# Moving the projections' loads into the modulation stage, and issuing two heads of the distance matrix ahead instead of six

### Which function is being tuned?

```python
mod = (_silu(L0_c) @ L0_wmod).reshape(L0_c.shape[0], 6, 1, -1)      # six vectors for each batch
h = _layernorm(x, axis=-1) * (1 + ca) + sa
q, k, v = (heads(h @ W + b) for each of Wq, Wk, Wv)
pos_emb = dist_emb[pos_l - pos_r + M - 1]
rel_q = jnp.einsum('bhld,lrd->bhlr', q, pos_emb)
rel_k = jnp.einsum('bhrd,lrd->bhlr', k, pos_emb)
scores = (jnp.einsum('bhqd,bhkd->bhqk', q, k) + rel_q + rel_k) / 4
ctx = softmax(scores) @ v
x = x + ga * layer_norm_of(ctx @ Wo + bo + h)
x = x + gb * two_of_eight_experts(_layernorm(x) * (1 + cb) + sb)
```

### What was edited?

The tiles x, wqk, wv, bqk and bv are now allocated ahead of modulation and handed to both stages. Modulation's SyncE queue issues the weight loads behind its own five loads, and its GpSimd queue issues x of batches 0 and 1. The vectors (md) get a semaphore of their own: VectorE waits for x alone, GpSimd for md. In attention, SyncE waits for the first copy of k between heads 1 and 2, GpSimd makes two of the four copies before its first subtraction and the others after heads 0 and 2; in later batches the third copy comes after head 16 and not 15.

```diff
-def modulation(nc, ins, mod_d, tab_d):
+def modulation(nc, ins, mod_d, tab_d, first):
+    x, wqk, wv, bqk, bv, x_loaded, w_loaded = first
...
                 sp.dma_start(beta[:], ins["beta"].partition_broadcast(NB)).then_inc(loaded, 16)
+                for i, name in enumerate(("wq", "wk")):
+                    sp.dma_start(wqk[:, i], ins[name].rearrange("(k p) n -> p k n", p=P)).then_inc(w_loaded, 16)
+                    sp.dma_start(bqk[:, i], ins["b" + name[1]]).then_inc(w_loaded, 16)
+                sp.dma_start(wv[:], ins["wv"].rearrange("(k p) n -> p k n", p=P)).then_inc(w_loaded, 16)
+                sp.dma_start(bv[:], ins["bv"].partition_broadcast(P)).then_inc(w_loaded, 16)
                 sp.wait_ge(table_done, 1)
...
+            @block.gpsimd
+            def _(pool):
+                x_v = ins["x"].rearrange("b (t p) e -> b p t e", p=P)
+                for u in range(2):
+                    pool.dma_start(x[:, u], x_v[u]).then_inc(x_loaded[u], 16)
...
 def projections(...):
             @block.sync
             def _(sp):
-                (the six weight loads above)
...
                     later(pool, h_done, b - 1)
-                    pool.dma_start(x[:, u], x_v[b]).then_inc(x_loaded[u], 16)
-                    pool.dma_start(md[:, u], mod_d[b, SA:CA1 + 1, :].partition_broadcast(P)).then_inc(x_loaded[u], 16)
+                    if b >= 2:
+                        pool.dma_start(x[:, u], x_v[b]).then_inc(x_loaded[u], 16)
+                    pool.dma_start(md[:, u], mod_d[b, SA:CA1 + 1, :].partition_broadcast(P)).then_inc(md_loaded[u], 16)
...
                     pool.wait_ge(xn_done, b + 1)
+                    pool.wait_ge(md_loaded[u], 16 * (b // 2 + 1))
...
-                    dve.wait_ge(x_loaded[u], 32 * (b // 2 + 1))
+                    dve.wait_ge(x_loaded[u], 16 * (b // 2 + 1))
...
 def attention(...):
-        K_PLACES, Q_FIRST = (10, 12, 15, 18), 10
+        K_PLACES, Q_FIRST = (10, 12, 16, 18), 10
...
-                for i in range(BG):
+                for i in range(2):
                     copy_k(0, i, 0)
                 for n in range(NH + GH + 2):
                     head(n // U, n % U)
                     for i, place in enumerate(K_PLACES):
                         b = (n - place) // H + 1
-                        if (n - place) % H == 0 and 1 <= b < nb:
+                        if (n - place) % H == 0 and b < nb:
                             copy_k(b, i, 2 * (n + 1))
...
                     for j in range(H):
+                        if H * b + j == 2:
+                            sp.wait_ge(k_copied, 1)
                         load_r(g, H * b + j, j)
```

More of the change, by code:

```diff
@@ L224, in inverse_root, with projections @@
     then(nc.vector.tensor_tensor(y, y, t, ALU.mult))
-def projections(nc, ins, mod_d, tab_d, h_d, n_d, rows_d, v_d, nat, n_stored, early, nb=NB):
+def projections(nc, ins, mod_d, tab_d, h_d, n_d, rows_d, v_d, nat, n_stored, early, first, nb=NB):
     tab, k_early, tab_loaded, k_loaded, k_copied = early
+    x, wqk, wv, bqk, bv, x_loaded, w_loaded = first
     ctx = ExitStack()
@@ L239, in sem @@
             return ctx.enter_context(nc.semaphore(name))
[L241 to L244, removed]
         ident = sb("a_ident", [P, P])
         identb = sb("a_identb", [P, P], BF16)
-        x = sb("a_x", [P, 2, TT, E])
         md = sb("a_mod", [P, 2, 2, E])
@@ L269, in projections @@
         h_stored = [sem(f"a_h_stored{u}") for u in range(2)]
-        w_loaded = sem("a_w_loaded")
         ident_zero = sem("a_ident_zero")
@@ L273, in projections @@
         ident_done = sem("a_ident_done")
-        x_loaded = [sem(f"a_x_loaded{u}") for u in range(2)]
+        md_loaded = [sem(f"a_md_loaded{u}") for u in range(2)]
         root_in = sem("a_root_in")
@@ L309, in _ @@
             def _(sp):
[L310 to L314, removed]
                 def store_nat(g, i):
@@ L1786, in program @@
     r_d = [scratch(f"r{g}_scratch", [NT, P, RPITCH]) for g in range(NG)]
-    modulation(nc, ins, mod_d, tab_d)
     with ExitStack() as ctx:
@@ L1800, in program, with sb @@
         early = tab, k_early, tab_loaded, k_loaded, k_copied
-        projections(nc, ins, mod_d, tab_d, h_d, n_d, rows_d, v_d, nat, n_stored, early)
+        with ExitStack() as inner:
+            def sb(name, shape):
+                return inner.enter_context(nc.sbuf_tensor(name, shape, F32))
+            x_loaded = [inner.enter_context(nc.semaphore(f"ma_x_loaded{u}")) for u in range(2)]
+            w_loaded = inner.enter_context(nc.semaphore("ma_w_loaded"))
+            first = (sb("ma_x", [P, 2, TT, E]), sb("ma_wqk", [P, 2, KC, E]), sb("ma_wv", [P, KC, E]),
+                     sb("ma_bqk", [P, 2, KC]), sb("ma_bv", [P, E]), x_loaded, w_loaded)
+            modulation(nc, ins, mod_d, tab_d, first)
+            projections(nc, ins, mod_d, tab_d, h_d, n_d, rows_d, v_d, nat, n_stored, early, first)
         distances(nc, n_d, r_d, nat, n_stored, early)
```

### What did one profiled run look like?

How to read it: one execution, slowest core, us unless ns; L and a number is a source line. 1 busy time by engine, 2 the same in 40 slices (tenths; PEclk the granted TensorE clock), 3 DMA queues, 4 the chain that set the end, 5 groups by cost and what they waited for, 6 DMA issues and landing times. The chain is left out here.

```text
span 2885.2 us, 53492 instructions
## 1 busy us (share of the span) xinstructions
PE 2521.4 (87%) x19084; PEld 1753.8 (61%) x19084; DVE 2055.5 (71%) x5771; ACT 1627.6 (56%) x2069; POOL 1883.5 (65%) x1535
## 2 busy tenths in 40 slices
PE   3988688788878888599999999999999499999998
PEld 1655477677767777366666666666666355555553
DVE  4767277667767777577777777777777388888885
ACT  1645556566556666277878778788877222222222
POOL 2333356565765564488888888888888356666664
PEclk7999777778778778599999999999999799999999
DMA  3688799999999999999999999999998312222210
GB/s 117 226 296 269 259 401 386 378 400 385 398 393 387 376 404 388 316 328 317 302 313 308 312 310 306 304 306 301 314 301 266 132 68 77 77 77 77 77 48 24
DMA packets 301960, 773.59 MB, mean 268 GB/s; under 512 B 37608, under 2 KB 104496, under 8 KB 258048
## 3 DMA queue, kind: packets, MB, share of 16 engines
q1 hardware_dynamic: 277152, 660.82, 66.6%
q10 hardware_dynamic: 17888, 86.27, 9.2%
q0 software_dynamic: 6656, 23.07, 2.3%
HBM read 417.39 MB, written 352.63 MB: 267 GB/s over the span
## 5 line engine op out<-in xcount | busy, mean ns | idle before, releaser
L952 POOL TENSOR_SCALAR t_neg<-t_neg,t_low 128x512 f32<-128x512 f32 x512 | 793.6, 1563 | 121.5 <-DVE t_low L1153 117.2
L1153 DVE CUSTOM_DVE_ANT_1 t_neg<-t_ps,t_r 128x512 f32<-128x512 f32 x1024 | 667.6, 686 | 250.5 <-issue 245.5
L1215 ACT ACTIVATE t_eT<-t_pt 128x1024 f32<-128x1024 f32 x512 | 524.3, 1024 | 211.6 <-PE t_pt L1072 211.0
L1072 PE MATMUL t_pt<-t_ident,t_neg 128*128 128x128 f32 x4096 | 617.3, 273 | 4.7 <-POOL t_neg L952 4.2
L1072 PEld LDWEIGHTS t_pt<-t_ident,t_neg 128*128 128x128 f32 x4096 | 516.4, 142 | 82.9 <-POOL t_neg L952 5.9
L1537 PE MATMUL e_pX<-e_we,e_h2T 128*128 128x512 f32 x1024 | 455.8, 596 | 14.3 <-DVE e_even L1745 14.3
L1060 PE MATMUL t_ps<-t_kb,t_qa 96*128 96x512 bf16 x1024 | 399.1, 390 | 62.0 <-DVE t_low L1153 37.2
L831 DVE TENSOR_TENSOR d_r<-d_pq,d_r 128x1024 f32<-128x1024 f32 x256 | 299.6, 1219 | 139.0 <-ACT d_r L804 103.8
L1205 ACT ACTIVATE t_neg<-t_neg,t_low 128x512 f32<-128x512 f32 x512 | 369.2, 721 | 46.3 <-DVE t_low L1153 46.3
L831 DVE TENSOR_TENSOR ad_nat<-d_pq,ad_nat 128x1024 f32<-128x1024 f32 x256 | 298.6, 1218 | 121.0 <-ACT ad_nat L804 99.5
L706 POOL COPY ad_nat<-ad_nat 32x2048 f32<-32x2048 f32 (+1 forms) x156 | 294.3, 1886 | 104.6 <-DMA ad_nat<-q_by_place_scratch 98.3
(11 more groups left out here) (156 smaller groups left out, 3269.6 us busy)
## 6 DMA issues: line engine op xcount, KB each, us to landing
t_r<-r_scratch SPq DMA_DIRECT2D x1024, 256.0 KB, 6.5
r_scratch<-d_r SPq DMA_DIRECT2D x128, 1024.0 KB, 9.3
r_scratch<-ad_nat SPq DMA_DIRECT2D x128, 1024.0 KB, 7.0
ad_nat<-q_by_place_scratch ACTq DMA_DIRECT2D x78, 256.0 KB, 6.3
q_rows_scratch<-a_part SPq DMA_DIRECT2D x16, 768.0 KB, 4.7
k_rows_scratch<-a_part SPq DMA_DIRECT2D x16, 768.0 KB, 6.7
q_by_place_scratch<-ad_nat SPq DMA_DIRECT2D x6, 2048.0 KB, 16.8
k_by_place_scratch<-ad_nat SPq DMA_DIRECT2D x6, 2048.0 KB, 19.4
```

Source lines behind the costliest of these rows:

```text
L952: nc.gpsimd.tensor_scalar(neg[:, j % RING, t, :], neg[:, j % RING, t, :], low[:, j % RING, t:t + 1], None, ALU.subtract).then_inc(pool_sub, 1)
L1072: last = nc.tensor.transpose(p_t[t // 2][:, t % 2, c, :], neg[:, j % RING, t, c * P:(c + 1) * P], ident[:])
L1153: nc.vector.tensor_tensor_reduce(out=neg[:, j % RING, t, :].rearrange("p (c r) -> p c r", r=TB), in0=p_s[t % 2][:].rearrange("p (c r) -> p ...
L1215: nc.scalar.activation(to, p_t[half][:], ACT.Exp, scale=(1.0 if half else -1.0)).then_inc(exped, 1)
```

### What were the times without the change?

| | us |
|---|---|
| median of 3 runs | 2890.61 (2886.45 to 2895.83) |
| the profiled execution | 2886.97 |
| its span | 2885.2 |
| TensorE busy | 2521.4 (87%) |
| VectorE busy | 2055.5 (71%) |
| GpSimd busy | 1883.5 (65%) |
| ScalarE busy | 1627.6 (56%) |
| 16 DMA engines, mean | 268 GB/s |

### What was expected?

Stages run one after the other, so both starts lie on the path, and TensorE was taken to pace attention after its start. The terms 7 + 5 = 12 us off 2890.6 gave 2878 us, range 2868 to 2889.

### What happened to the run time?

The kernel needs nearly the same time, 0.13% less.

Over 22 runs of each kernel, the median after is 2885.31 us (2881.36 to 2891.33) and before 2889.48 us (2886.02 to 2895.83). The ratio is 0.9987, 95% interval 0.9981 to 0.9993: 4.2 us less by the medians. That is a small difference, but the interval leaves 1 out. The profiled execution took 2883.51 us, its span is 2881.6 us. Busy times hardly move: TensorE 2523.7 us, VectorE 2058.4, GpSimd 1884.1, ScalarE 1628.4.

A forecast was written before the change was run, and what follows sets the result against it.

The forecast's parts named there:

- start of the projections: Before the projections: statistics no longer wait for bv, 10 us saved, less 2 to 4 us in modulation; 7 us stay.
- start of attention: At attention's first heads: GpSimd subtracts from about 1203, first turn about 5 us sooner, lasting to the end.
- gain of over 0.3%: Whole kernel: faster by over 0.3%, chance 0.68; within 0.3% had 0.28, slower by over 0.3% had 0.04.
- Two heads, not six, in the queue: Attention's start: head 1's distances no longer share the queue with heads 2 to 5; no size of its own.
- the prediction's path to a slower kernel: Attention: heads 2 and on late, and head 16's copy makes TensorE wait about 1 us in 16 batches; 2900 us.
- The copy at head 16: Later batches of attention: moving a copy of about 1 us from head 15 to 16 should cost nothing.

### Why was the prediction half right?

The forecast was 2878 us, in a range of 2868 to 2889, from 7 us at the start of the projections and 5 us at the start of attention. Measured were 2885.31 us, 4.2 us less than before (2889.48): inside the range, but a third of the forecast gain, and not the gain of over 0.3% that was held likeliest (0.68). One of the two terms held; the other came to nothing, and a cost put at nothing was real. The range holds the result because it reached up almost to the time before, not because both mechanisms were right.

**Main cause of the measured outcome.** Moving the loads of the weights and of x into modulation saves about 7 us: alone it took 2881.96 us beside 2889.06 of before. The attention part gives none of its expected 5 us, because the loads of the distances (the position-dependent part of the scores, 1 MB a head) hold the first heads back however soon the first turn comes. It also costs 0.17 to 0.20 us in each later batch, some 2.6 us over attention (GpSimd's copy of k behind head 16 of a batch and not 15). Alone it took 2890.45 us beside 2889.06, a ratio of 1.0004 (0.9994 to 1.0013): no gain, and a loss too small for these medians to show by themselves. In the profiled executions, 6.66 us saved before the projections, 0.2 us left of the early first turn, and 2.6 us lost over the batches make 4.3 us (the two profiled spans are 3.6 us apart, the medians 4.2); the 0.2 us are less than two executions of the same code differ by.

**Start of the projections: right.** The step was 10 us saved, because the first statistics would no longer wait for the weights' loads, less 2 to 4 us because modulation's own loads would share the DMA engines. The first multiply came 6.66 us earlier, and modulation's first instruction 3.54 us later (12.36 and not 8.82 us). The vectors landed in time. The saving lasts: with the loads alone it is 7.5 us at the first multiply and 7.1 us at the end. The Trainium skill, DMA: Bandwidth & Descriptors, Rules for kernel authors, says that transfers issued from different engines run on the same 16 DMA engines and interleave; the 3.54 us, with x issued by GpSimd and modulation's loads by SyncE, agree.

**Start of attention: the first turn right, the gain wrong.** The step was that the first turn comes 5 us sooner and that an earlier start lasts to the end, because TensorE sets the pace. The first turn (TensorE's transposes of a score tile) did come 5.5 us sooner beyond the shift of the stage. But TensorE does not set the pace in the first 46 us of attention: the window was read from a later batch, where it is busy 62.9 of 65 us, and in the first 46 us it is busy 26.0. There the DMA engines are full (share 1.01; but 1.03 in the later batch too, so the share proves nothing by itself). They bring 8 MB of distances, batch 0's rows of q and k and part of batch 1's; head 7's distances land 46.0 us after the stage's start in the kernel after and 46.3 us in the kernel before, and VectorE adds them 0.15 us after they land in both. Whatever was gained earlier waits there. The last head that VectorE waits for is head 13, which lands at 71.4 us after and 71.7 before; from head 16 on the distances are over 3 us early. The cause is shown by taking bytes away: with half the distances of heads 0 to 5 left out, head 7 landed at 34.4 us, TensorE stayed 9.55 us busy in the 10 us where it had been 7.99, VectorE waited for no landing after head 1, and the kernel took 2879.48 us beside 2889.77, a ratio of 0.9961 where the whole change has 0.9987.

**Two heads, not six, in the queue: no effect seen.** The step was that head 1's distances no longer share the queue with those of heads 2 to 5. Head 1's distances landed at 22.5 and 24.6 us in the two kernels that issue six heads at once, and at 21.7, 24.4 and 23.5 in three that issue two: no difference outside their own spread. Heads 2 to 5 were issued behind head 1 on the same queue, and the wait moved little: before, heads 2 to 5 went out at 4.2, 8.9, 17.5 and 21.9 us of the stage, after at 13.8, 15.6, 18.9 and 21.3. Nor did they land late, as the prediction's path to a slower kernel had it: heads 2 and 3 landed at 24.4 and 27.1 us, and at 25.2 and 27.9 before. What head 1 does share the engines with are the 2 MB of q's and k's rows on ScalarE's queue, issued in both kernels. Their 256 packets of 8 KB take 10.1 us of all 16 engines within the first 24 us (10.8 before), so 10.1 x 16 / 256 = 0.63 us each, while four packets of 2 KB of the distances, the same bytes, take 4 x 0.088 = 0.35 us when the distances run alone. The Trainium skill, SBUF — State Buffer, Door 1: The DMA port swizzle, states that partitions 0 to 31 reach 8 of the 16 ports that DMA uses; those rows go to 16 or 32 partitions a load, and 0.63 against 0.35 us fits with that, but doesn't show it. No run here loads them by themselves, and the distances' packets beside them grew too, to 0.13 to 0.2 us. Later in attention, where one such load is issued a head and not twelve at once, its packets took 0.47 us beside distance packets of 0.106 us, four of which are 0.42 us. Holding back half of those rows until head 1 had landed brought head 1 3 us sooner and head 7 6 us later in the trace, and gained nothing: 2888.15 us beside 2889.77, a ratio of 0.9988.

**Part of the early turns ran at the low clock.** In the kernel before, TensorE's first turn came 24.5 us into the stage, and the granted clock went from 1.2 to 2.4 GHz at 27.7 us. After, the first turn came at 19.0 us and the clock rose at 28.4: work that was brought forward was done at 0.27 us a transpose and not 0.15 (1.06 and 0.60 us for four). The clock did not come up sooner with the first turn: behind head 0's turns TensorE was busy for only 1.45 of 4 us (1198.50 to 1202.50, while head 1's distances were awaited), and the clock rose in the work that followed.

**The copy at head 16: wrong.** The step was that GpSimd's copy of k, 1 us long, costs nothing when it moves by one head in each batch, since TensorE sets the pace and GpSimd had 8 us to spare in 65. GpSimd's spare time over a batch is not spare time at each head: behind head 15 the copy sits in an idle stretch, behind head 16 it makes head 17's subtraction 1.2 us late, and 0.2 us of it reaches the additions of head 19. The distance of like heads rose from 65.18 to 65.37 us; with the copy alone put back behind head 15 in the whole change it was 65.19 and the kernel took 2883.34 us beside 2889.06 (ratio 0.9980, whose interval touches the whole change's, so it is the batch that shows it). The prediction's path to a slower kernel named this very place, at 1 us a batch, five times too much.

**What stays open.** The traces differ within the distances stage, which the change does not touch: at the 97th of its 256 stores they stand 346.5 to 353.1 us after the stage's start, and the stage ends after 862.3 to 865.5 us. So single executions of the same code wander by several us. With half of the rows of q and k held back, head 8's exponential came 6.3 us later than in the whole change in the one trace, while the ratios of the medians are 0.9988 and 0.9987; why is open. With half the distances the medians moved by some 7.5 us and the trace by 4.5 us at head 16. Whether issuing two heads or six matters by less than 2 us can't be told from these runs: the wait was not run by itself. Nor were x and the weights moved one at a time, so which of them costs modulation its 3.54 us is open.

### What carries over to other kernels?

When a stage starts with full DMA engines, an earlier first instruction is worth nothing until the bytes ahead of the next wait are fewer: follow the landings head by head to the last one that an engine waits for, and read the window of that stretch, not of a later one. Here a wait put before later transfers of a queue did not visibly speed what was issued ahead of them; holding back what shared the engines from another queue did, by 3 us, and the bytes held back were then late. Where several small jobs are slotted among the steps of a loop, the idle time before each step decides, and one place further can cost in every turn; so put a part of a change that only helps the first turn where the later turns don't see it.

### What did the runs show of the hardware that was not expected?

- With twelve loads of 16 or 32 partitions issued at once, their packets of 8 KB took 0.63 us in the mean (0.67 before) beside packets of 2 KB to 128 partitions, which rose to 0.13 to 0.2 us from 0.088 us alone. Together they moved 183 to 211 GB/s in stretches of 4 us (160 to 205 before), and the distances alone 387 (383 before), and the engines' busy share was 0.99 to 1.10 at either rate, from 4 us after the stage's start on. With one such load issued a head, the 8 KB packets took 0.47 us.
- The granted clock rose 26 to 32 us after attention's start in all seven kernels, whether the first turn came at 18.6 or at 26.4 us; in two it fell back for 6.8 and 3.4 us.
- The start of attention to head 8's exponential took 56.4 us in one execution and 58.6 in another with the same code in that stage.
